# The last unit of a four-layer graph network in two halves, with its final normalisation on VectorE

**Profile.** How to read it: one execution, slowest core, us unless ns; L and a number is a source line. 1 busy time by engine, 2 the same in 40 slices (tenths; PEclk the granted TensorE clock), 3 DMA queues, 4 the chain that set the end, 5 groups by cost and what they waited for, 6 DMA issues and landing times.

```text
span 1044.1 us, 24672 instructions
## 1 busy us (share of the span) xinstructions
PE 1020.7 (98%) x8130; PEld 1004.5 (96%) x8130; DVE 761.5 (73%) x3193; ACT 839.9 (80%) x2540; POOL 748.9 (72%) x1011
## 2 busy tenths in 40 slices
PE   8899999999999999999999999999999999999995
PEld 6699999999999999999999999999999999999994
DVE  4876777777777777777777777777777787777543
ACT  3578888888888888888888888888888888888762
POOL 3566777777777777777777777777777777777762
PEclk8999999999999999999999999999999999999998
DMA  5200010001111101110110111110010011000000
GB/s 167 61 21 22 22 31 32 10 22 32 32 32 31 31 3 30 32 32 31 32 31 2 32 32 31 31 32 27 6 32 32 31 32 32 17 15 12 1 12 31
DMA packets 39557, 30.83 MB, mean 30 GB/s; under 512 B 2435, under 2 KB 39427, under 8 KB 39430
## 3 DMA queue, kind: packets, MB, share of 16 engines
q1 hardware_dynamic: 39136, 29.11, 9.4%
q10 hardware_dynamic: 294, 0.15, 0.1%
HBM read 20.86 MB, written 8.39 MB: 28 GB/s over the span
## 4 chain that ended last, share of the span: by engine, by line
PE 94%; DVE 3%; ACT 1%; POOL 1%; issue 1%; ACTq 0%; POOLq 0%; DVEq 0%
PE bank_c L694 28%; PE bank_d L694 25%; PE bank_a L694 20%; PE bank_b L694 7%; PE bank_c L889 3%; PE bank_c L902 3%; PE bank_a L991 1%; PE bank_b L687 1%; PE bank_d L687 1%; PE bank_b L720 1%; PE bank_d L710 1%; PE bank_d L705 1%; PE bank_b L710 1%; PE bank_a L710 1%; PE bank_b L705 1%
## 5 line engine op out<-in xcount | busy, mean ns | idle before, releaser
L498 POOL TENSOR_TENSOR h_l<-h_s,h_h 128x512 fp32r<-128x512 f32 x128 | 162.7, 1294 | 4.0 <-ACT h_h L1266 3.9
L694 PE MATMUL bank_c<-p_t,proj 128*128 128x128 f32 x1024 | 132.5, 277 | 1.5 <-ACT p_t L1254 0.8
L1664 DVE SCALAR_TENSOR_TENSOR h_s<-elu,bank_c 128x512 f32<-128x512 f32 x128 | 87.8, 686 | 59.9 <-POOL elu L519 59.8
L519 POOL TENSOR_SCALAR elu<-elu 128x512 f32<-128x512 f32 x128 | 79.7, 623 | 64.8 <-ACT elu L1259 64.8
L694 PEld LDWEIGHTS bank_c<-p_t,proj 128*128 128x128 f32 x1024 | 122.1, 191 | 2.6 <-ACT p_t L1254 1.3
L437 POOL TENSOR_TENSOR norm_rstd<-norm_var_eps,half_c 128x2 f32<-128x2 f32 x160 | 110.4, 698 | 4.1
L694 PE MATMUL bank_d<-wo_h,h_h 128*128 128x258 f32 x512 | 105.3, 287 | 0.0
L694 PE MATMUL bank_d<-wo_l,h_h 128*128 128x258 f32 x512 | 103.2, 283 | 0.0
L1248 ACT ACTIVATE p<-z,neg_max 128x128 f32<-128x128 f32 x256 | 100.4, 410 | 0.0
L1234 ACT COPY proj<-bank_c 128x344 f32<-128x344 f32 x192 | 86.1, 448 | 16.3 <-PE bank_c L694 13.9
L1549 DVE TENSOR_SCALAR x<-bank_a,norm_moments,norm_rstd 128x256 f32<-128x256 f32 x128 | 63.6, 539 | 48.6 <-POOL norm_rstd L437 48.3
(11 more groups left out here) (193 smaller groups left out, 3345.3 us busy)
## 6 DMA issues: line engine op xcount, KB each, us to landing
xt_s<-x_t_in_dram SPq DMA_DIRECT2D x64, 128.0 KB, 3.3
x<-x_in_dram SPq DMA_DIRECT2D x32, 256.0 KB, 3.0
out_dram<-result SPq DMA_DIRECT2D x32, 256.0 KB, 3.3
wh_stage<-wh_in_dram SPq DMA_DIRECT2D x4, 256.0 KB, 6.0
h_s<-wo_in_dram SPq DMA_DIRECT2D x1, 1024.0 KB, 7.8
p<-w_t_in_dram SPq DMA_DIRECT2D x1, 512.0 KB, 6.2
p_t<-ff_in_dram SPq DMA_DIRECT2D x2, 256.0 KB, 3.9
w_s<-w_in_dram SPq DMA_DIRECT2D x1, 256.0 KB, 2.7
```

The lines of the kernel that those rows point to most:

```text
L498: pool.tensor_tensor(h_l[:, h, :, :, :], h_s[:, h, :, :, :], h_h[:, h, :, :, :].bitcast(F32), ALU.subtract).then_inc(h_lo, 1)
L519: pool.tensor_scalar(elu3[:, h % 2, :], elu3[:, h % 2, :], 1.0, -1.0, ALU.mult, ALU.add)\
L694: last = nc.tensor.matmul(dst, left, right, start=(opens and not adds and k == 0), stop=(closes and k == len(pairs) - 1))
L1664: nc.vector.scalar_tensor_tensor(h_s[:, h, :, :, :].rearrange("p c b n -> p (c b n)"), elu3[:, h % 2, :], 0.0, (bank_c0, bank_c1)[h % 2][: ...
```

**Old kernel.**

| what | value |
|---|---|
| median of 3 runs | 1043.72 us (1043.62 to 1045.95) |
| the profiled execution, time and span | 1045.97 us, 1044.1 us |
| TensorE busy | 1020.7 us, 98% |
| ScalarE / VectorE / GpSimd busy | 839.9 / 761.5 / 748.9 us |
| TensorE in the chain of waits that ended last | 94% |
| TensorE busy in 1032 to 1038 us, and in 1038 to 1045 us | 1.99 us, 0.00 us |
| granted TensorE clock: 13.4 to 18, 18 to 20, 20 to 23, 23 to 27 us | 0.64, 0.50, 0.75, 1.00 |

**Task.**

```python
h = elu(gat_heads(x, adj, W_heads, a_heads))     # 4 heads, concatenated
out = elu(gat_heads(h, adj, W_out, a_out))       # the output mix, then elu
ffn = maximum(out @ w1 + b1, 0.0) @ w2 + b2
y = ffn + out
L3 = (y - mean(y)) / sqrt(var(y) + 1e-5) * gamma + beta   # norm3
x = layernorm(x + L3)                                     # norm4, the result
```

**Modification.** In the last unit (`s.last`) each step behind the output mix is issued twice. Up to the second product the halves are feature chunks, with `bank_d0` and `bank_c1` for the mix and `bank_d1` and `bank_c0` for the first product; from the bias sum on they are the two samples. The last normalisation of the last unit is one VectorE operation for each sample that subtracts the mean and multiplies with the reciprocal deviation, into `x0`, and each sample has a store of its own. Some counts of spare products differ, in the first and in the last unit.

```diff
+        last_mix, last_ff1 = (bank_d0, bank_c1), (bank_d1, bank_c0)
             def store(s):
+                if s.last:
+                    for b in range(G):
+                        sp.wait_ge(norm4.done, s.n + b)
+                        sp.dma_start(unit(out, s.before)[:, b, :], x0[:, b, :]).then_inc(stored, 16)
+                    return
+            def last_norm(s, norm, b):
+                at = s.before * norm.raises + b * 2
+                pool.wait_ge(norm.averaged, s.before * 2 + b * 2 + 2)
+                if norm.on_act:
+                    pool.wait_ge(norm.done, s.before)
+                pool.tensor_tensor(norm.var_eps[:, b:b + 1], norm.moments[:, b, 1:2], eps_c[:, b:b + 1], ALU.add)\
+                    .then_inc(norm.scaled, 1)
+                pool.wait_ge(norm.scaled, at + 1)
+                pool.tensor_tensor(norm.rstd[:, b:b + 1], norm.var_eps[:, b:b + 1], half_c[:, b:b + 1], ALU.pow)\
+                    .then_inc(norm.scaled, 1)
             def d_output_low(s):
+                if s.last:
+                    for c in range(DC):
+                        pool.wait_ge(o_hi, s.n + c)
+                        pool.tensor_tensor(o_l[:, c, :], o_s[:, c, :], o_h[:, c, :].bitcast(F32), ALU.subtract)\
+                            .then_inc(o_lo, 1)
+                    return
             def d_relu_low(s):
+                if s.last:
+                    for c in range(DC):
+                        pool.wait_ge(relu_hi, s.n + c)
+                        pool.tensor_tensor(relu_l[:, c, :], relu_s[:, c, :], relu_h[:, c, :].bitcast(F32), ALU.subtract)\
+                            .then_inc(relu_lo, 1)
+                    return
...
             def d_ff1(s):
+                if s.last:
+                    for c in range(DC):
+                        pe.wait_ge(o_hi, s.n + c)
+                        for m in range(DC):
+                            cols = slice(m * P, (m + 1) * P)
+                            product(last_ff1[m][:, m * G * P:(m + 1) * G * P],
+                                    [(ff1_h[:, c, cols], o_h[:, c, :]), (ff1_l[:, c, cols], o_h[:, c, :])],
+                                    opens=(c == 0), closes=False)
+                    return
...
             def d_ff2(s):
+                if s.last:
+                    for b in range(G):
+                        rows = slice(b * P, (b + 1) * P)
+                        for c in range(DC):
+                            nc.tensor.matmul(bank_a0[:, b * D + c * P:b * D + (c + 1) * P], o_s[:, c, rows],
+                                             ident[:, :], is_transpose=True, start=(b == 0 and c == 0), stop=False)
+                    for c in range(DC):
+                        pe.wait_ge(relu_hi, s.n + c)
+                        for b in range(G):
+                            rows = slice(b * P, (b + 1) * P)
+                            product(bank_a0[:, b * D:(b + 1) * D],
+                                    [(relu_h[:, c, rows], ff2_h[:, c, :]), (relu_h[:, c, rows], ff2_l[:, c, :])],
+                                    adds=True, closes=False)
+                    return
...
-                u.unit(0, 3, spare, 15, bank_b0, W0_COLUMNS)
+                u.unit(0, 3, spare, 12, bank_b0, W0_COLUMNS)
-                u.unit(0, 2, spare, 5, bank_a1)
+                u.unit(0, 2, spare, 3, bank_a1)
-                u.unit(31, 6, spare, 11, bank_b0)
+                u.unit(31, 6, spare, 5, bank_b0)
-                u.unit(31, 6, spare, 7, bank_b0)
+                u.unit(31, 6, spare, 3, bank_b0)
-                u.unit(0, 2, spare, 4, bank_a0)
+                u.unit(0, 2, spare, 5, bank_a0)
+                u.unit(0, 2, spare, 1, bank_b0, W0_COLUMNS)
...
             def d_elu_exp(s):
+                if s.last:
+                    for c in range(DC):
+                        act.wait_ge(mixed4, s.n + c)
+                        half = slice(c * G * P, (c + 1) * G * P)
+                        nc.scalar.activation(elu4[:, half], last_mix[c][:, half], ACT.Exp).then_inc(elu_exp4, 1)
+                    return
             def d_relu(s):
+                if s.last:
+                    for m in range(DC):
+                        act.wait_ge(ff1_out, s.n + m)
+                        nc.scalar.activation(relu_s[:, m, :], last_ff1[m][:, m * G * P:(m + 1) * G * P],
+                                             ACT.Relu, bias=fb1_c[:, m:m + 1]).then_inc(relu_made, 1)
+                        act.wait_ge(relu_made, s.n + m)
+                        nc.scalar.copy(relu_h[:, m, :], relu_s[:, m, :]).then_inc(relu_hi, 1)
+                    return
             def d_norm4(s):
+                if s.last:
+                    return
...
+            def last_moments(s, norm, b):
+                nc.vector.bn_stats(norm.stats[:, b, :], norm.y[:, b, :]).then_inc(norm.averaged, 1)
+                dve.wait_ge(norm.averaged, s.before * 2 + b * 2 + 1)
+                nc.vector.bn_aggr(norm.moments[:, b, :], norm.stats[:, b, :]).then_inc(norm.averaged, 1)
             def d_sum4(s):
+                if s.last:
+                    for b in range(G):
+                        dve.wait_ge(norm3.scaled, s.n * 2 + b * 2)
+                        nc.vector.scalar_tensor_tensor(norm4.y[:, b, :], norm3.y[:, b, :], norm3.rstd[:, b:b + 1],
+                                                       x3_b[:, s.before % 2 * G + b, :], ALU.mult, ALU.add)\
+                            .then_inc(norm4.summed, 1)
+                        dve.wait_ge(norm4.summed, s.n + b)
+                        last_moments(s, norm4, b)
+                    for b in range(G):
+                        dve.wait_ge(norm4.scaled, s.before * norm4.raises + b * 2 + 2)
+                        nc.vector.tensor_scalar(x0[:, b, :], norm4.y[:, b, :], norm4.moments[:, b, 0:1],
+                                                norm4.rstd[:, b:b + 1], ALU.subtract, ALU.mult).then_inc(norm4.done, 1)
+                    return
```

More of the change, by code:

```diff
@@ L419, in _ @@
             run_turns(turn)
-            sp.wait_ge(stored, 16 * UNITS)
+            sp.wait_ge(stored, 16 * (UNITS - 1) + 16 * G)
         @block.gpsimd
         def _(pool):
+            def last_norm(s, norm, b):
[8 more added lines that the diff above has]
+                    .then_inc(norm.scaled, 1)
             def variance_eps(s, norm):
+                if s.last and norm in (norm3, norm4):
+                    for b in range(G):
+                        last_norm(s, norm, b)
+                    return
                 pool.wait_ge(norm.averaged, s.n * 2)
@@ L522, in d_elu_less @@
             def d_elu_less(s):
+                if s.last:
+                    for c in range(DC):
+                        pool.wait_ge(elu_exp4, s.n + c)
+                        half = elu4[:, c * G * P:(c + 1) * G * P]
+                        pool.tensor_scalar(half, half, 1.0, -1.0, ALU.mult, ALU.add).then_inc(elu_low4, 1)
+                    return
                 pool.wait_ge(elu_exp4, s.n)
@@ L957, in d_mix @@
                         k = c * G + b
-                        last = product(bank_d0[:, k * P:(k + 1) * P],
+                        dst = last_mix[c] if s.last else bank_d0
+                        last = product(dst[:, k * P:(k + 1) * P],
                                        [(proj4[:, b, c * P:(c + 1) * P], att4.p_t[:, b, :])])
+                    if s.last and c == 0:
+                        last.then_inc(mixed4, 1)
                 last.then_inc(mixed4, 1)
             def d_ff1(s):
+                if s.last:
[7 more added lines that the diff above has]
+                    return
                 pe.wait_ge(o_hi, s.n)
@@ L971, in d_ff1_low @@
             def d_ff1_low(s):
+                if s.last:
+                    for c in range(DC):
+                        pe.wait_ge(o_lo, s.n + c)
+                        for m in range(DC):
+                            cols = slice(m * P, (m + 1) * P)
+                            last = product(last_ff1[m][:, m * G * P:(m + 1) * G * P],
+                                           [(ff1_h[:, c, cols], o_l[:, c, :])], adds=True, closes=(c == DC - 1))
+                            if c == DC - 1:
+                                last.then_inc(ff1_out, 1)
+                    return
                 pe.wait_ge(o_lo, s.n)
@@ L994, in d_ff2_low @@
             def d_ff2_low(s):
+                if s.last:
+                    for c in range(DC):
+                        pe.wait_ge(relu_lo, s.n + c)
+                        for b in range(G):
+                            rows = slice(b * P, (b + 1) * P)
+                            last = product(bank_a0[:, b * D:(b + 1) * D], [(relu_l[:, c, rows], ff2_h[:, c, :])],
+                                           adds=True, closes=(c == DC - 1 and b == G - 1))
+                    last.then_inc(ff2_out, 1)
+                    return
                 pe.wait_ge(relu_lo, s.n)
@@ L1279, in d_output_high @@
             def d_output_high(s):
```

(22 more changed lines are left out.)

**Estimate beforehand.** Latency was taken to bound the last unit's stretch, TensorE the steady turns. Gains of 3.0 + 1.2 + 0.2 + 0.3 = 4.7 us gave 1039.0 us, range 1037.3 to 1041.3 us.

**After the run.** The kernel needs nearly the same time, 0.26% less.

| what | before | after |
|---|---|---|
| median | 1043.68 us (14 runs, 1043.41 to 1045.95) | 1040.62 us (14 runs, 1039.87 to 1044.05) |
| ratio, 95% interval | | 0.9974 [0.9966, 0.9983] |
| profiled execution, time and span | 1045.97 us, 1044.1 us | 1040.03 us, 1038.2 us |
| TensorE busy | 1020.7 us | 1014.7 us |
| start of the last unit's output scores (`d_scores`) | 1019.87 us | 1017.22 us |

The kernel is 3.1 us faster by the medians, 0.3% of its time. Nine of the changed kernel's 14 runs took 1039.9 to 1040.7 us and five 1043.1 to 1044.1 us, so by the means the gain is 2.6 us (1044.07 against 1041.48 us). The two spans differ by 5.9 us. Of this, 2.65 us lie ahead of `d_scores`, where the profiled execution of before had a lower TensorE clock in its first unit (granted 0.67 and 0.65 from 13 to 23 us) and the one of after had not (1.00).

What follows compares the result with a forecast made beforehand.

Steps and rivals of the forecast that it cites:

- latency bounds the last unit: Last unit, behind the output mix: steps wait for whole tiles one after another, so latency, not any engine's throughput, is the limit.
- First part: Last unit, first exponential to bias sum, 8.65 us: halves overlap, so the sum starts at 1031.0 us, 3.0 us earlier.
- The rule of half the time: First part of the last unit: each half tile is taken to cost half its row's time.
- the 0.6 us for the earlier start: Last unit's first exponential: starts about 0.6 us earlier, as the first half of the mix is done then.
- both of GpSimd's remainders: First part of the last unit: the longest links, 1.29 and 1.28 us; other chunk's work was to overlap them once cut.
- Second part: Last unit, bias sum to end of last scaling: 7.6 us becomes 6.4 us, 1.2 us less.
- the statistics of VectorE keep their sum: Second part of the last unit: VectorE's statistics take the same total time when halved.
- Last store: End of the last unit: the last store is half as big, perhaps 0.2 us less.
- Start: First unit: spare products end 0.5 us after the normalised tile is ready; three fewer return up to 0.5, counted 0.3 us.
- The way to the other side: First and last units: fewer spare products keep TensorE's clock low longer, about 5 us, leaving 1044.5 us; chance of slower 0.03.

**Why the prediction was right in direction and range, and 1.6 us too high in the gain.**

The main cause of the measured outcome is the shorter chain of the last unit, from its output scores to the landing of its output: 24.23 us before, 20.98 to 21.09 us in the four traces that have the whole of the last unit's change, so 3.1 to 3.3 us. With the last unit's change alone the kernel took 1040.92 us against 1044.02 us; with the first unit's alone 1043.81 us against 1044.02 us, ratio 1.0002. Of the 3.2 us, the halves by feature chunk give 2.06 us (the stretch is 22.17 us with them alone), VectorE's last normalisation 0.83 us (21.34 us with both), and the halves by sample with their two stores 0.3 us (about 21.0 us with all). The time of 1040.62 us lies inside the forecast range of 1037.3 to 1041.3 us. The ratio of 0.9974 [0.9966, 0.9983] is a gain of 0.26%, so the outcome that had been given a chance of 0.80, a gain of over 0.3%, was narrowly missed.

- **That latency bounds the last unit** held: 3.2 us less chain gave 3.1 us less time.
- **First part, from the exponential to the bias sum, forecast 3.0 us, measured 2.1 us.** This is the term that failed most, and in two ways. The size: a half tile was taken at half its row's time. Half tiles of bias sum, elu and rounding took 404 to 420 ns where half the whole is 309 to 350 ns, a remainder 738 ns where half is 646 ns. The output's last remainder ended 1.14 us earlier (forecast 1.5 us). The rule of half the time, with the 0.6 us for the earlier start, gives 1.9 us for this: half of the 2.53 us of exponential, elu, output and rounding, and 0.6 us. So the forecast 1.5 us is less than its own rule gives, and nothing in its working says why. The path: the forecast named both of GpSimd's remainders, 1.29 and 1.28 us, as the longest links. The first was one. The second was not, in the kernel before already: it ended at 1033.10 us, and the products that read it started at 1033.26 us behind other products, without a wait. So its 1.28 us were not there to be won; the halves only stay off the chain. The relu stage still became 1.00 us shorter (forecast 1.5 us), by TensorE: 0.89 us less from the last rounding to the bias sum, as the first chunk's products run under the second chunk's relu and rounding, and 0.36 us from an earlier start of the relu, less 0.25 us that ScalarE took longer.
- **Second part, from the bias sum to the last scaling, forecast 1.2 us, measured 0.7 us.** That the statistics of VectorE keep their sum did not hold. Three of the four power operations hide behind VectorE, one more than forecast, but that of norm3 had mostly been hidden before. Over both samples at once, with VectorE applying the last normalisation, this stretch is 6.74 us, with halves by sample 6.86 us: VectorE's steps ran 0.60 us longer and 0.48 us were hidden. The gain is that of the two shift steps (the last scaling starts 1.08 us behind the moments instead of 1.56 us) and of 0.74 us on VectorE for 1.09 us on ScalarE.
- **Last store, forecast 0.2 us, measured 0.4 us.** 128 KB landed in 1.7 us, 256 KB in 2.1 us.
- **Start, three fewer spare products ahead of the first unit's transposes, forecast 0.3 us, measured nothing** (ratio 1.0002 [0.9992, 1.0013]). The step read the wait at the transposes from an execution whose clock had fallen there: the thirty spare records took 5.11 us and ended last. At full clock they took 3.51 us, TensorE is idle for 0.93 us behind them with all 15 spare products, and the transposes wait for VectorE.
- **The way to the other side, a clock that stays low longer after fewer spare products, priced at about 5 us** (1039.0 us and 5 us are 1044.0 us, not the 1044.5 us forecast for that case). The medians show nothing of it, the long runs do. With the first unit's spare products changed and nothing else, three of 11 runs took 1046.8 to 1047.4 us, where the longest of 21 runs of the kernel before took 1045.93 us. Of all 43 runs of kernels with the changed first unit, 12 took 3.0 to 4.2 us more than the shortest of their kernel; of 63 with the first unit as before none took more than 2.6 us more. One such long run was profiled, of the changed kernel with 15 spare products again ahead of the transposes (1044.49 us). Its TensorE was at the lower level at 14.4 us (ten spare records took 2.50 us against 1.38 us) and again from 36 to 41 us (granted 0.66), and its last unit began 4.0 to 4.4 us later than in the four traces at full clock behind 13 us. That the clock explains the other long runs is likely and not shown; which of the changed counts brings them stays open. Lower clock is no effect of the change alone: the kernel before had it from 13 to 23 us and lost 2.2 us by it, and one execution of the changed kernel lost 1.1 us (granted 0.57 from 35 to 39 us; 1041.59 us, where four others took 1040.45 to 1040.59 us).

Sum: 3.0 + 1.2 + 0.2 + 0.3 = 4.7 us forecast; 2.1 + 0.7 + 0.4 + 0 = 3.2 us by the traces, 3.1 us by the medians. The fixed cost of an instruction, paid twice, is what the first two terms share; the relu's remainder taken for a link and the wait of the start are errors of the path. That the time still fell into the range owes something to the width of the range.

The Trainium skill, Perfetto Trace Analysis, section Optimizing Scalar/DVE Operations, states a fixed data-access overhead for each instruction, about 125 ns for VectorE on PSUM and 93 ns for ScalarE on SBUF, with about twice that in profiled latency. The trace agrees that there is such a cost for each instruction: the second half of the bias sum cost 140 ns more than its columns, that of ScalarE's rounding 191 ns. The 191 ns are about twice the page's figure, the 140 ns are not. The Trainium skill, DMA: Bandwidth & Descriptors, section Anatomy of one DMA — SWDGE (gpsimd) path, gives about 2.0 us plus bytes at 436 GB/s for one transfer that GpSimd issues. As an estimate from that page 128 KB less saves 0.3 us of a 2.6 us transfer. These stores were issued by SyncE, and the traces have 0.4 us of 2.1 us; the measurement decides.

**What to carry to other kernels.**

Price a piece that is to be cut in two by a row of the half shape, or add a fixed cost for each extra instruction (140 to 190 ns here), and redraw the chain with those numbers. Count a long row as a link only when something waits for it: the second remainder of 1.28 us had no one waiting. Where one engine already holds a chain nearly end to end, as VectorE in these normalisations, halving hides little; handing the last step to it and dropping the steps in between gave more (0.83 against 0.3 us). Before a wait of the first turns is counted, look at the same place in an execution at full clock; compare two traces from a common point behind it. And read the long runs beside the median: the changed start gave the median nothing, and its long runs were longer, and the last unit's change alone ran in 1040.55 to 1042.65 us in its five runs, where the whole change reached 1044.05 us.

**What the runs showed of the hardware that was not expected.**

- The same instruction stream ran its first units at different TensorE clocks from execution to execution: 0.67 and 0.65 granted from 13 to 23 us in one trace, 1.00 in another with the same first unit.
- The granted clock of a window does not show all of it. The long execution with fifteen spare products in the changed kernel has 1.00 here, while the ten spare records in it took 2.50 us, against 1.38 us in the changed kernel's trace. In all eight traces ten such records at 1.75 us took 2.50 us as well, and the granted clock of 0 to 5 us reads 1.00:

```profile
11.00:17.00 6.00, 5.54 (x22) 3.45 (x21) 2.66 (x19) 1.78 (x7) 0.20 (x1) 1.00 0.14 39
```

- GpSimd's power took 0.70 us on two columns and 0.55 us on one, so two single ones cost 0.40 us more than one of two.
